# GpSimd in place of ScalarE for six bf16 casts of Q in a transformer block's first attention, with a new order of all stages

## The edit

In the first attention (k = 0), for batches 1, 2 and 3, GpSimd makes Q's two casts (three copies of Q's first part, two of its second) with tensor_copy, and ScalarE's parts1 and parts2 return at once for them. GpSimd takes over the waits that ScalarE had. Batch 0 and the second attention (k = 1) stay as they were. ORDER is written anew from end to end with the same stages. Among the moves: the four feature stages of the first attention stand together ahead of usum 0, qkv 1 and its squares stand ahead of heads2 0, qkv 2 and 3 and their squares and heads 1 ahead of T 0 0, and consts (GpSimd's constants, before behind heads2 2) between parts2 0 0 and parts1 0 1. The diff, with ORDER cut to its first part:

```diff
 ORDER = """
-norm 0 2; vectors; pads; atanh 0 2; variance 0 2; adacols; ada 0; ada 1; center 0 2; features 0 0; clip 0 0; clip2 0 0; features 0 1;
-usum 0; qkv 0; qkvsquares 0; qkvsums 0; weights 0; weights 1; heads 0; adacols2; features 0 2; weights 2; features 0 3; heads2 0;
-parts1 0 0; weights 3; ada 2; qkv 1; usum 1; parts2 0 0; clip 0 1; img 0; qkvsquares 1; ada 3; qkvsums 1; stacks 0 0; heads 1; clip2 0 1;
-T 0 0; heads2 1; parts1 0 1; qkv 2; T 0 1; parts2 0 1; Tvalues 0 0; qkvsquares 2; qkv 3; qkvsquares 3; qkvsums 2; qkvsums 3; T 0 2;
-stacks 0 1; heads 2; heads2 2; consts; Tvalues 0 1; T 0 3; Tvalues 0 2; T 1 0; Tvalues 0 3; parts1 0 2; T 1 1; parts2 0 2; w12a;
-Tvalues 1 0; T 1 2; Tvalues 1 1; Tdone 0; parts1 0 3; T 1 3; Tvalues 1 2; stacks 0 2; parts2 0 3; Tvalues 1 3; T 2 0; Tdone 1;
...
+norm 0 2; pads; atanh 0 2; variance 0 2; vectors; adacols; center 0 2; ada 0; ada 1; features 0 0; features 0 1; features 0 2;
+features 0 3; usum 0; clip 0 0; clip2 0 0; qkv 0; qkvsquares 0; qkvsums 0; heads 0; qkv 1; qkvsquares 1; weights 0; weights 1; weights 2;
+heads2 0; weights 3; clip 0 1; usum 1; img 0; parts1 0 0; ada 2; clip2 0 1; qkv 2; parts2 0 0; consts; qkv 3; qkvsquares 2; qkvsums 1;
+qkvsquares 3; stacks 0 0; heads 1; adacols2; heads2 1; ada 3; parts1 0 1; T 0 0; T 0 1; Tvalues 0 0; T 0 2; qkvsums 2; parts2 0 1;
+Tvalues 0 1; T 0 3; qkvsums 3; heads 2; w12a; stacks 0 1; heads2 2; parts1 0 2; Tvalues 0 2; T 1 0; Tvalues 0 3; T 1 1; Tvalues 1 0;
+parts2 0 2; T 1 2; Tvalues 1 1; T 1 3; stacks 0 2; parts1 0 3; parts2 0 3; Tvalues 1 2; Tdone 0; T 2 0; Tvalues 1 3; T 2 1; Tdone 1;
...
 """
@@ gpsimd, parts1(k, b)
+                if k == 0 and b > 0:
+                    pool.wait_ge(s["qk_ready0"], 2 * b + 2)
+                    if b >= HB:
+                        ring.wait_full(pool, "stacks", 0, b - HB, 2 * RT - 1)
+                        ring.wait_full(pool, "stacks", 0, b - HB, 2 * RT - 2)
+                    places = stack[:, 0, ts].rearrange("p t h (k d) -> p (t h) k d", d=HD)[:, :, 0:3, :]
+                    c.do(g.tensor_copy(places, bc(QK[:, 0, tiles(b), :].rearrange("p t (h d) -> p (t h) d", d=HD), 2, 3)))
+                    c.settle()
                 for i in range(2):
                     part1 = 0 if i == 0 else 1
-                    pool.wait_ge(s[f"first_part{i}"], n // 2 + 1)
+                    if i == 1:
+                        pool.wait_ge(s["first_part1"], n // 2 + 1)
+                    elif k == 1 or b == 0:
+                        pool.wait_ge(s["first_part0"], b + 2 if k == 1 else 1)
@@ gpsimd, parts2(k, b)
-                    pool.wait_ge(s[f"second_part{i}"], n // 2 + 1)
+                    if i == 1:
+                        pool.wait_ge(s["second_part1"], n // 2 + 1)
+                    elif k == 1 or b == 0:
+                        pool.wait_ge(s["second_part0"], b + 2 if k == 1 else 1)
+                    else:
+                        pool.wait_ge(s["first_rest"], n + 1)
+                        places = stack[:, 0, ts].rearrange("p t h (k d) -> p (t h) k d", d=HD)[:, :, 3:5, :]
+                        c.do(g.tensor_copy(places, bc(resid[:, 0, tiles(b), :].rearrange("p t (h d) -> p (t h) d", d=HD), 2, 2)))
+                        c.settle()
@@ scalar, parts1(k, b)
+                if k == 0 and b > 0:
+                    return
                 ts = tiles(b % HB)
                 act.wait_ge(s[f"qk_ready{k}"], 2 * b + 2)
-                if k == 0 and b == 0:
+                if k == 0:
                     act.wait_ge(s["pads_made"], PADS)
-                if k == 1 or b >= HB:
+                else:
```

More of the change, by code:

```diff
@@ L77 @@
-stacks 0 1; heads 2; heads2 2; consts; Tvalues 0 1; T 0 3; Tvalues 0 2; T 1 0; Tvalues 0 3; parts1 0 2; T 1 1; parts2 0 2; w12a;
-Tvalues 1 0; T 1 2; Tvalues 1 1; Tdone 0; parts1 0 3; T 1 3; Tvalues 1 2; stacks 0 2; parts2 0 3; Tvalues 1 3; T 2 0; Tdone 1;
-out_squares 0; T 2 1; heads_out 0; masks; stacks 0 3; heads_out2 0; Tvalues 2 0; T 2 2; Tvalues 2 1; T 2 3; resultT 0; resultT 1;
-Tvalues 2 2; T 3 0; heads_out3 0; result 0; result 1; vsquares 0 0; vsquares 0 1; mobius 0 0; img 1; Tvalues 2 3; T 3 1; Tvalues 3 0;
@@ L81 @@
[L81 to L96, removed]
@@ L97 @@
-maxparts 3 2; out 0; maxparts 3 3; eimg 2; maxparts 3 4; U 1 3; Uvalues 1 2; U 2 0; Uvalues 1 3; U 2 1; maxparts 3 5; maxT 3; Uvalues 2 0;
-U 2 2; Uvalues 2 1; U 2 3; Uvalues 2 2; U 3 0; Udone 1; Uvalues 2 3; U 3 1; Uvalues 3 0; outT 1; U 3 2; Uvalues 3 1; U 3 3; Udone 2;
-Uvalues 3 2; Uvalues 3 3; maxparts 3 6; eimg 3; outT 2; Udone 3; out 1; out 2; outT 3; out 3
+norm 0 2; pads; atanh 0 2; variance 0 2; vectors; adacols; center 0 2; ada 0; ada 1; features 0 0; features 0 1; features 0 2;
+features 0 3; usum 0; clip 0 0; clip2 0 0; qkv 0; qkvsquares 0; qkvsums 0; heads 0; qkv 1; qkvsquares 1; weights 0; weights 1; weights 2;
@@ new lines @@
+out_squares 0; stacks 0 3; masks; heads_out 0; heads_out2 0; Tvalues 2 0; T 2 2; Tvalues 2 1; T 2 3; Tvalues 2 2; resultT 0; resultT 1;
+T 3 0; heads_out3 0; result 0; result 1; vsquares 0 0; vsquares 0 1; mobius 0 0; Tvalues 2 3; Tvalues 3 0; T 3 1; tanh 0 0; T 3 2; Tdone 2;
+share 0 0; Tvalues 3 1; T 3 3; sum 0 0; norm 1 0; Tvalues 3 2; atanh 1 0; Tvalues 3 3; Tdone 3; out_squares 1; variance 1 0; heads_out 1;
+center 1 0; features 1 0; heads_out2 1; heads_out3 1; resultT 2; resultT 3; result 2; features 1 1; result 3; vsquares 0 2; vsquares 0 3;
@@ new lines @@
+mobius 0 1; w12b; utt; tanh 0 1; share 0 1; usum2 0; sum 0 1; norm 1 1; atanh 1 1; clip 1 0; gu 0; variance 1 1; clip2 1 0; f2norm 0;
+center 1 1; f2norm2 0; f2 0; f2 1; features 1 2; features 1 3; vsquares 1 0; vsquares 1 1; usum2 1; mobius 1 0; clip 1 1; tanh 1 0;
+clip2 1 1; gu 1; share 1 0; sum 1 0; f2norm 1; f2norm2 1; f2 2; x1T 0; x1T 1; logits 0; router 0; f2 3; router2 0 0; shared 0; router2 0 1;
+router2 0 2; router2 0 3; router2 0 4; router2 0 5; router2 0 6; vsquares 1 2; rw1 0; router2 0 7; router2 0 8; router2 0 9; router2 0 10;
@@ new lines @@
+router2 0 11; router2 0 12; router2 0 13; downs 0; router2 0 14; router2 0 15; router2 0 16; gateT 0; vsquares 1 3; mobius 1 1; gate 0;
+tanh 1 1; share 1 1; down 0; x3 0; sum 1 1; x1T 2; x1T 3; logits 1; router 1; qkv3 0; parts1 1 0; parts1 1 1; router2 1 0; router2 1 1;
+router2 1 2; parts2 1 0; shared 1; parts2 1 1; router2 1 3; router2 1 4; router2 1 5; router2 1 6; router2 1 7; rw1 1; router2 1 8;
+router2 1 9; img 1; router2 1 10; stacks 1 0; router2 1 11; router2 1 12; router2 1 13; router2 1 14; stacks 1 1; router2 1 15;
@@ new lines @@
+router2 1 16; M 0 0; M 0 1; gateT 1; M 0 2; gate 1; M 0 3; image 0; maxparts 0 0; downs 1; maxparts 0 1; maxparts 0 2; maxparts 0 3;
+maxparts 0 4; maxparts 0 5; maxparts 0 6; eimg 0; down 1; M 1 0; maxT 0; x3 1; M 1 1; qkv3 1; parts1 1 2; U 0 0; img 2; U 0 1; parts2 1 2;
+img 3; parts1 1 3; M 1 2; M 1 3; stacks 1 2; Uvalues 0 0; U 0 2; parts2 1 3; maxparts 1 0; maxparts 1 1; maxparts 1 2; maxparts 1 3;
+maxparts 1 4; maxparts 1 5; maxT 1; M 2 0; maxparts 1 6; Uvalues 0 1; U 0 3; Uvalues 0 2; U 1 0; stacks 1 3; M 2 1; M 2 2; M 2 3; M 3 0;
@@ new lines @@
+eimg 1; image 1; maxparts 2 0; maxparts 2 1; maxparts 2 2; Uvalues 0 3; U 1 1; Uvalues 1 0; U 1 2; maxparts 2 3; maxparts 2 4; Udone 0;
+M 3 1; Uvalues 1 1; U 1 3; outT 0; maxparts 2 5; maxT 2; M 3 2; out 0; M 3 3; maxparts 2 6; maxparts 3 0; maxparts 3 1; maxparts 3 2;
+maxparts 3 3; Uvalues 1 2; maxparts 3 4; maxparts 3 5; U 2 0; maxparts 3 6; Uvalues 1 3; U 2 1; maxT 3; eimg 2; Uvalues 2 0; U 2 2;
+Uvalues 2 1; U 2 3; Uvalues 2 2; U 3 0; Uvalues 2 3; U 3 1; Udone 1; Uvalues 3 0; U 3 2; Uvalues 3 1; U 3 3; outT 1; Udone 2; Uvalues 3 2;
@@ L100 @@
+Uvalues 3 3; eimg 3; outT 2; Udone 3; out 1; out 2; outT 3; out 3
 """
```

## The computation

```python
xn = layer_norm(logmap0(x))
xm = expmap0(xn * (1 + sc_msa) + sh_msa)
q = _to_heads(plin(xm, w_q, b_q))
k = _to_heads(plin(xm, w_k, b_k))
v = _to_heads(plin(xm, w_v, b_v))
qt, kt, vt = (logmap0(q), logmap0(k), logmap0(v))
scores = jnp.einsum('bhqd,bhkd->bhqk', qt, kt) / math.sqrt(HD)
attn = jax.nn.softmax(scores, axis=-1)
out_h = expmap0(jnp.einsum('bhqk,bhkd->bhqd', attn, vt))
...
x = x + _L0_cond_ref(...)   # the block that holds this attention
x = x + _L1_cond_ref(...)   # mixture of experts
x = x + _L2_cond_ref(...)   # linear layer
x = x + _L3_cond_ref(...)   # causal attention
```

## The kernel as it stood

| | |
|---|---|
| median of 3 runs | 255.45 us (255.12 to 257.71) |
| profiled execution, its own time | 253.17 us |
| its span | 251.3 us |
| PE busy | 193.5 us (77%) |
| DVE (VectorE) busy | 180.5 us (72%) |
| ACT (ScalarE) busy | 152.9 us (61%) |
| POOL (GpSimd) busy | 79.6 us (32%) |
| chain that ended last, by engine | DVE 37%, PE 29%, ACT 18%, issue 8%, POOL 4% |

### Its profile

The page is one execution under the profiler, slowest core; times in us unless marked ns, Lnnn a source line. Parts: engine busy times, 40 slices in busy tenths (PEclk is TensorE's granted clock), DMA queues, the critical chain, the costliest instruction groups (busy, mean ns, idle before and its releaser), DMA issues.

```text
span 251.3 us, 4844 instructions
## 1 busy us (share of the span) xinstructions
PE 193.5 (77%) x1681; PEld 115.2 (46%) x1681; DVE 180.5 (72%) x625; ACT 152.9 (61%) x303; POOL 79.6 (32%) x127
## 2 busy tenths in 40 slices
PE   0529877799896628727799888999996887898885
PEld 0327544346553217706596335443452542354454
DVE  2755889786846886487658974999898988773334
ACT  4253969999999756545622816482074662469960
POOL 1521326345302111214230040521415542257650
PEclk9999999999997985955558999999999999999999
DMA  6791000000000000000000000000000000000002
GB/s 198 170 282 43 1 3 1 3 0 4 3 1 3 0 0 0 1 1 3 0 0 0 1 0 3 0 1 3 0 0 7 0 4 4 3 4 27 3 1 63
DMA packets 8683, 5.27 MB, mean 21 GB/s; under 512 B 1774, under 2 KB 8276, under 8 KB 8660
## 3 DMA queue, kind: packets, MB, share of 16 engines
q1 hardware_dynamic: 8584, 4.95, 7.4%
q10 hardware_dynamic: 76, 0.02, 0.0%
HBM read 4.35 MB, written 0.52 MB: 19 GB/s over the span
## 4 chain that ended last, share of the span: by engine, by line
DVE 37%; PE 29%; ACT 18%; issue 8%; POOL 4%; DMA 2%; ACTq 1%; DVEq 0%; POOLq 0%
ACT PT L652 10%; DVE mword L1599 9%; PE PS L900 3%; PE PS L855 3%; PE PS L914 2%; PE PS L878 2%; PE PS L838 2%; DMA rows<-in_mask_Bx1x1xS_ff 2%; ACT stackT L641 2%; PE PS L958 1%; POOL root_y L472 1%; PE PS L992 1%; PE PS L1053 1%; DVE stackT L1557 1%; PE PS L813 1%
## 5 line engine op out<-in xcount | busy, mean ns | idle before, releaser
L652 ACT ACTIVATE PT<-PS 128x1024 f32<-128x1024 f32 (+1 forms) x64 | 55.3, 925 | 4.9 <-PE PS L878 4.7
L900 PE MATMUL PS<-PT,V 128*32 128x256 f32 (+1 forms) x512 | 31.5, 365 | 4.6 <-ACT PT L652 1.7
L1599 DVE TENSOR_REDUCE mword<-PS 128x6 f32<-128x768 f32 x32 | 28.9, 949 | 1.8 <-PE PS L1092 1.7
L472 POOL TENSOR_TENSOR root_y<-root_s,minus_half 128x4 f32<-128x4 f32 (+1 forms) x14 | 15.9, 1134 | 44.2 <-DVE root_s L1153 36.1
L451 POOL TENSOR_TENSOR raw<-QK,stack 128x256 f32<-128x256 f32 x16 | 10.9, 690 | 52.6 <-ACT stack L627 41.7
L878 PE MATMUL PS<-stackT 48*128 48x256 bf16 (+2 forms) x256 | 20.7, 260 | 8.9 <-ACT PT L652 4.5
L512 POOL TENSOR_SCALAR_AFFINE_SELECT PT<-PT 128x512 f32<-128x512 f32 x32 | 20.4, 638 | 21.6 <-ACT PT L652 20.6
L900 PEld LDWEIGHTS PS<-PT,V 128*32 128x32 f32 x512 | 13.8, 110 | 16.9 <-issue 5.8
L878 PEld LDWEIGHTS PS<-stackT 48*128 48x128 bf16 (+1 forms) x256 | 8.3, 94 | 23.0 <-ACT PT L652 10.0
L641 ACT ACTIVATE stackT<-PS 128x1024 bf16<-128x1024 bf16 x16 | 15.6, 1027 | 4.4 <-PE PS L855 4.4
L855 PE MATMUL PS<-ident,stack 128*128 128x128 bf16 x256 | 16.1, 219 | 2.4 <-POOL stack L462 2.2
(11 more groups left out here) (268 smaller groups left out, 436.1 us busy)
## 6 DMA issues: line engine op xcount, KB each, us to landing
x<-in_x SPq DMA_DIRECT2D x1, 512.0 KB, 3.9
raw<-in_L_cond_rw SPq DMA_DIRECT2D x2, 256.0 KB, 5.5
out<-x SPq DMA_DIRECT2D x4, 128.0 KB, 1.9
OT<-in_L_cond_w_ada SPq DMA_DIRECT2D x1, 384.0 KB, 4.3
bias<-in_L_cond_b_ada SPq DMA_DIRECT2D x1, 384.0 KB, 5.8
raw<-in_L_cond_sw SPq DMA_DIRECT2D x3, 128.0 KB, 5.5
wf<-in_L_cond_w_f SPq DMA_DIRECT2D x1, 256.0 KB, 3.5
w<-in_L_cond_w_f SPq DMA_DIRECT2D x1, 256.0 KB, 3.6
```

The source lines that it names most:

```text
L472: c.do(g.tensor_tensor(roots(root_y, h), roots(root_s, h), minus_half[:, 0:n], ALU.pow), s["root_answered"])
L652: c.do(a.activation(PT[:, i % NPT, :, 0:width], pbanks(name, b, gr, j)[:, :, 0:width], ACT.Exp, scale=INV_SQRT_HD), pair.emptied_by(name, ...
L900: m = t_.matmul(PS[32 * j:32 * j + 32, RING + ring.place(*use), q0:S], V[:, RT * b + kc, 4 * gr + j, :], PT[:, i % NPT, j % 2, kc * S:kc * ...
L1599: c.do(v.tensor_reduce(mword[:, b, :, 2 * ch:2 * ch + 2].rearrange("p k e -> p e k"), src[:, :, 0:3 * P].rearrange("p e (k n) -> p e k n", ...
```

## Expected

The prediction took ScalarE to bound the first attention. From 255.45 us it took 4.5 us for the casts and added 1 us for the new order, giving 252.0 us, range 247.5 to 256.5 us.

## Timing with the edit

New time over old: 0.986, so faster.

| | before | after |
|---|---|---|
| median of 20 runs | 255.78 us | 255.50 us |
| shortest and longest | 253.16 to 260.67 us | 250.87 to 259.22 us |
| ratio of the runs with a high granted clock | | 0.986, 95% interval 0.982 to 0.990 |
| profiled execution | 253.17 us, span 251.3 us | 252.70 us, span 251.0 us |

Both programs' runs spread over some 8 us with TensorE's mean granted clock (the changed kernel: 250.95 us at 0.918, 259.22 us at 0.865), so the ratio compares only runs that were not slowed in this way. The kernel became faster by 1.4%. The plain medians of 20 differ by 0.1% only.

What follows compares the result with a forecast made beforehand.

Steps and rivals of the forecast that it cites:

- Step 1: First attention: ScalarE is the limit, so taking six casts from it, 3 x 1.50 us, saves 4.5 us.
- Step 2: First exponentials and later stages: the new order starts exponentials 1 to 2 us later, net loss 1 us.
- Step 3: First attention: GpSimd's casts take 1.6 to 3.5 us a batch, and GpSimd keeps ahead of ScalarE.
- The rival: First attention: GpSimd's casts take 6.4 us a batch, stacks arrive late, about 259 us; chance of over 1% slower 0.16.

## Afterwards

### Why the prediction was right in its sum and wrong in its terms

The forecast was 255.45 - 4.5 + 1 = 252.0 us. The measured ratio of 0.986 puts the changed kernel some 3.5 us below the kernel before, and at a mean granted clock of about 0.925 it took 249.8 to 250.4 us against 253.2 us. The sum held by luck. The casts by themselves cost 1.9 us where 4.5 us were to be won, and the new order on top of them won 5.1 us where 1 us was to be lost; the two errors made up for each other.

**The main cause.** The gain belongs to the new order together with the casts' move, and to neither alone. With the casts on GpSimd and the old order the kernel took 0.8% more (255.1 against 253.2 us at nearly equal clock); with the new order and the casts on ScalarE it took 2.8% more, of which about half goes with a lower granted clock (some 1.4% at like clocks); with both it took 1.4% less in one comparison and 2.3% less in another. So what either is worth depends on the other. Taken in the forecast's order, at clocks of 0.924 to 0.926, the casts added 1.9 us and the new order then took off 5.1 us (255.1 to some 250.0 us). With both, but the new order kept only for the first quarter or so of the stages, it took 0.7% less; in its single run at a clock of 0.925 that is 2.2 of the 3.4 us.

**Step 1, "ScalarE is the limit, so 3 x 1.50 = 4.5 us taken from it shorten the attention": failed.** In the old order four of the casts, 3.0 us of ScalarE's work, were left out on all engines, and the kernel was not faster (ratio 1.007, 1.001 to 1.012). ScalarE was 98.5% busy from 50 to 60 us in the kernel before, but TensorE was busy for 9.64 of the same 10 us, and the forecast left it out. TensorE's transposes of batch 2's split, which the next scores need, stood in its list behind scores and values of batches 0 and 1 and the finish of batch 0. They started at 57.3 us in the kernel before and at 57.7 us without the four casts, and in the 8 us ahead of them TensorE idled for only 0.4 us in the kernel before and so had little waiting to lose there. ScalarE's time turned into waits for scores, 2.5 us there. With the casts alone on GpSimd its idle time from first to last exponential rose from 1.9 to 6.1 us.

**Step 2, "the new order costs 1 us net": failed, and with the casts moved it has the opposite sign.** The forecast saw its cost rightly, a later first exponential (0.8 us, at 36.6 instead of 35.8 us, where it said 1 to 2 us), but not what it is for. Three things change in the rows. TensorE's projections to q, k and v of batches 2 and 3, 3.1 us of work, run ahead of the first exponential and no longer inside the full stretch. The copy into `w` that VectorE makes in stage w12a runs at 44.5 us and not at 54.0 us. And batch 2's transposes stand ahead of the finish of batch 0's attention, so that they start at 54.6 us and not at 57.3 us. No run changed one of the three alone, so which of them carries the gain is argued and not shown. In two executions at mean clocks of 0.924 and 0.925 the last exponential ends at 83.5 us against 85.8 us, and the spans are 248.1 and 251.3 us. That 2.3 us of the 3.2 us are there by the end of the first attention fits the run that had only the first part of the new order. The order needs the casts gone from ScalarE: with them there, GpSimd waited 6.05 us for one cast that stood behind six exponentials, and batch 1's transposes began at 48.8 us, against 43.6 us with the casts on GpSimd; in the one execution traced a stretch of TensorE at half clock is likely a part of that wait.

**Step 3, "GpSimd's casts take 1.6 to 3.5 us a batch, and it keeps ahead of ScalarE": nearly held.** The casts took 0.91 and 0.61 us, 1.51 us together, just below the range. GpSimd does not keep ahead everywhere: TensorE waits 0.99 us for it ahead of batch 2's transposes. The rival, strided casts at 5 ns an element, did not come: they cost 1.2 ns an element. Leaving four of them out of the changed kernel moved the end of the attention by 1.0 us and the span by 0.6 us (248.1 to 247.5 us).

**What the sum lacked: VectorE pays for GpSimd.** VectorE's busy time rose from 180.5 to 183.4 us with unchanged work. Its four products for Q and K of batches 2 and 3 took 1.43 us with GpSimd still, and 2.06 us beside GpSimd's cast. With the casts on GpSimd in the old order this stood on the path: from these products to the end of the copy for which TensorE's list waits, VectorE needed 1.9 us more (7.55 and not 5.64 us), and batch 2's transposes started 2.0 us later (59.3 us). That kernel lost 1.9 us. No run took this cost away by itself, so the rows suggest that it is the whole loss, but no run shows it. The Trainium skill, "SBUF — State Buffer", section "Who interferes with whom", says that a VectorE instruction with two SBUF inputs contends with a GpSimd instruction that reads SBUF. The trace agrees in kind: 0.63 us more for the products, beside a cast of 0.95 us.

**What remains of the spread.** One execution of the changed kernel ran TensorE at half clock (1.2 GHz) from 39 to 42 us, behind 2 us in which it worked 1.10 us; another, with the same 1.10 us there, kept 2.4 GHz. The first started batch 2's transposes 0.8 us later, and ended its last exponential 1.7 us later after a second, longer stretch at the lower clock near 80 us. The Trainium skill, "TensorE: Matmul & The Clock Gate", section "What's actually happening", says that the clock is gated by how busy the engine has been recently. The first trace agrees, since its clock fell behind a thin stretch (1.10 of 2 us); the second shows that the same thin stretch need not bring the fall.

### What to carry to other kernels

An engine that is 98% busy may still be worth nothing to relieve, if another is as full in the same stretch (TensorE, 9.64 of 10 us here) and its list puts the work that feeds the first behind other work: before pricing a move, read every engine's share of that stretch, and follow the producer of the full engine's next input through each engine's list. Price a move to another engine and the order that goes with it as one change, since each alone can lose (0.8% for the casts, some 1.4% at like clocks for the order) where both gain. When VectorE is busy, a cast moved to GpSimd is not free of charge even if GpSimd is idle: look for VectorE's instructions with two SBUF inputs beside it.

### What the hardware showed that was not expected

- VectorE's products of two SBUF tensors slowed beside GpSimd: four of 128x256 fp32 took 1.43 us alone, 1.91 us beside a subtraction of GpSimd and 2.06 us beside its cast.
- GpSimd cast 128x768 fp32 to bf16 in runs of eight in 0.91 us, and ScalarE took 0.86 us for the same, though GpSimd needs 0.32 us for a cast of 32 elements that are written one by one, 64 elements apart.
- In twenty runs the same program drew a mean granted TensorE clock from 0.865 to 0.918, and took 259.2 us at the one end and 251.0 us at the other; that is more than twice the effect of the change.
